# One of sixteen tiles' table rows taken by TensorE through node one-hots, with squares in place of the Gram product

**Trace summary.** How to read it: one execution, slowest core, us unless ns; L and a number is a source line. 1 busy time by engine, 2 the same in 40 slices (tenths; PEclk the granted TensorE clock), 3 DMA queues, 4 the chain that set the end, 5 groups by cost and what they waited for, 6 DMA issues and landing times.

```text
span 675.5 us, 9798 instructions
## 1 busy us (share of the span) xinstructions
PE 456.8 (68%) x2533; PEld 389.7 (58%) x2533; DVE 311.9 (46%) x687; ACT 105.4 (16%) x323; POOL 434.0 (64%) x538
## 2 busy tenths in 40 slices
PE   4886666557666756665565666565555699999984
PEld 4675444435544645554454545454444599999764
DVE  4644333343333343433343333334333477777786
ACT  2200000000000000000000000000000556666475
POOL 4777777777777777777777777777777233333500
PEclk9897777898798788778886766888877889999998
DMA  7654444334444333343433333432334157777303
GB/s 207 220 154 129 132 129 116 108 89 129 129 131 129 106 93 107 114 116 113 118 76 91 114 116 113 117 96 74 111 85 129 46 151 240 222 232 218 93 2 95
DMA packets 50002, 84.30 MB, mean 125 GB/s; under 512 B 12201, under 2 KB 25304, under 8 KB 49975
## 3 DMA queue, kind: packets, MB, share of 16 engines
q1 hardware_dynamic: 28690, 45.88, 21.0%
q0 software_dynamic: 13312, 27.29, 17.1%
q10 hardware_dynamic: 7973, 10.79, 4.7%
HBM read 63.82 MB, written 20.08 MB: 124 GB/s over the span
## 4 chain that ended last, share of the span: by engine, by line
POOL 54%; PE 18%; issue 18%; DMA 4%; DVE 4%; ACT 1%; POOLq 0%; SPq 0%; DVEq 0%; ACTq 0%
POOL res L608 40%; POOL work L608 13%; PE psH L811 7%; PE psC L811 7%; DMA res<-ytab,srci 2%; PE psH L678 1%; DVE res L1222 1%; DMA w1x<-in_L_gnn_W 1%; PE psX L707 1%; PE psT L876 1%; DMA ytab<-res 1%; PE psH L876 1%; DVE res L1224 0%; DMA work<-ytab,srci 0%; DVE res L1100 0%
## 5 line engine op out<-in xcount | busy, mean ns | idle before, releaser
L608 POOL DMA_INDIRECT res<-ytab,srci x300 | 284.3, 948 | 91.5 <-issue 90.3
L691 PE MATMUL psH<-w1e,work 128*128 128x256 f32 x200 | 74.2, 507 | 70.7 <-DVE res L1100 70.4
L608 POOL DMA_INDIRECT work<-ytab,srci x104 | 98.4, 946 | 31.8 <-issue 31.4
L1100 DVE TENSOR_TENSOR res<-psH,res 128x512 f32 (+1 forms) x50 | 34.6, 692 | 172.6 <-DMA res<-ytab,srci 171.3
L707 PEld LDWEIGHTS psX<-res 128*128 128x128 f32 x624 | 103.1, 235 | 6.9
L707 PE MATMUL psX<-res 128*128 128x128 f32 x624 | 102.1, 319 | 0.0
L691 PEld LDWEIGHTS psH<-w1e,work 128*128 128x128 f32 x200 | 45.5, 251 | 92.9 <-issue 71.7
L1185 DVE TENSOR_TENSOR work<-res,psX 128x512 f32<-128x512 f32 x103 | 70.6, 688 | 22.0 <-PE psC L811 13.8
L691 PE MATMUL psC<-w1e,work 128*128 128x256 f32 x100 | 38.2, 519 | 62.0 <-DVE work L1100 62.0
L633 POOL TENSOR_TENSOR agg<-agg,srci 128x64 f32 x104 | 32.3, 310 | 73.5 <-ACT srci L975 73.3
L691 PE MATMUL psT<-w1e,work 128*128 128x256 f32 x100 | 30.9, 435 | 50.0 <-DVE res L1100 50.0
(11 more groups left out here) (181 smaller groups left out, 464.7 us busy)
## 6 DMA issues: line engine op xcount, KB each, us to landing
work<-in_edge_attr SPq DMA_DIRECT2D x26, 512.0 KB, 4.6
spill<-work SPq DMA_DIRECT2D x26, 256.0 KB, 2.2
res<-spill SPq DMA_DIRECT2D x25, 256.0 KB, 3.4
res<-ytab,srci POOLq DMA_INDIRECT x300, 2.6
hot_dram<-hotb ACTq DMA_DIRECT2D x13, 256.0 KB, 2.9
hot_dram<-work ACTq DMA_DIRECT2D x13, 256.0 KB, 3.4
hotb<-hot_dram SPq DMA_DIRECT2D x13, 256.0 KB, 2.9
work<-hot_dram SPq DMA_DIRECT2D x13, 256.0 KB, 3.5
```

What stands on the lines that cost most here:

```text
L608: pool.indirect_dma_start(rows[:, j * F:(j + 1) * F], None, ytab, bass.IndirectOffsetOnAxis(ap=srci[:, j, g:g + 1], axis=0)).then_inc(gath ...
L691: last = pe.matmul(psP[q][:, b * 2 * F:(b + 1) * 2 * F], ea_cols(par, q, b), w1e[:, :, :].rearrange("p a f -> p (a f)"), start=True, stop= ...
L1100: dve.tensor_tensor(slot(i, par, q), psP[q][:, :], slot(i, par, q), ALU.add).then_inc(h_ready, 1)
```

**Starting point.**

- Profiled execution, device time: 677.29 us
- Its span: 675.5 us
- Busy share of the span: TensorE / VectorE / ScalarE / GpSimd: 68% / 46% / 16% / 64%
- Chain that ended last, by engine: GpSimd 54%, TensorE 18%, issue 18%, DMA 4%, VectorE 4%
- One-hot store `hot_dram<-hotb`, issue to landing: 2.9 us
- Edge loop, from the first table gather to the last: about 25 us to 528 us
- Second pass with its window sums: about 538 us to 635 us

**Computes.**

```python
h = jnp.concatenate([x[row], edge_attr], axis=1)
h = jax.nn.relu(_bn(h @ W1 + b1, g1, be1))             # mean and variance over all edges
s = jax.ops.segment_sum(h, col, num_segments=n)
cnt = jax.ops.segment_sum(jnp.ones((h.shape[0], 1), h.dtype), col, num_segments=n)
agg = jnp.where(cnt > 0, s / jnp.maximum(cnt, 1.0), 0.0)
h2 = jnp.concatenate([x, agg], axis=1)
h2 = jax.nn.relu(_bn(h2 @ W2 + b2, g2, be2))
out = jax.nn.relu(h2 @ Wl + bl)
# the kernel's result: _layernorm(x + out)
```

**Patch.** In cycles 2 to 21 GpSimd leaves out the gather of the first tile of the fourth group. The source numbers of these tiles are loaded on all partitions (`srcb`, 20 x 128 numbers), VectorE compares them with node numbers in four pieces (`NODECUT`, two buffers), and TensorE multiplies the 25 one-hots by the table's rows in SBUF and adds them to the group's PSUM. The Gram product leaves the edge loop: ScalarE squares three groups of each cycle, VectorE the fourth, and VectorE adds the squares up in PSUM; only the very last group still goes through the Gram product. The buffers of edge features and of target one-hots become single ones, the former loaded in two halves, and the counts' matmul moves by a cycle. `ysb`, `srcb` and the node numbers lie at the end of `res`, so the gathers of cycle 22 wait for the last node matmul. Some of TensorE's and ScalarE's Python loops become hardware loops.

```diff
+ROWS0 = 2
+ROWS1 = 22
...
-        eat = [work2[:, :, :].rearrange("p q e -> p (q e)"), work[:, 4:6, :].rearrange("p a f -> p (a f)")]
+        eat = work2[:, :, :].rearrange("p q e -> p (q e)")
+        sq = [work[:, 4, :], work[:, 5, :], work[:, 2, :]]
...
+        NODECUT = [(0, 7), (7, 13), (13, 19), (19, NT)]
+        nhot = [agg[:, H2 * P:H2 * P + 7 * P], agg[:, 3 * GF + H2 * XW:3 * GF + H2 * XW + 7 * P]]
...
             # gpsimd, gather(i, q)
+                if (i + 1) * KEEP * GF > TAB0 and q == 0:
+                    pool.wait_ge(nhot_used, len(NODECUT) * NR)
...
-                for j in range(TILES):
+                for j in range(1 if noded(i) and q == KEEP else 0, TILES):
...
             # tensor
-            def gram_step(i, par, q):
...
+            def node_rows(i, b):
+
+                t0, t1 = NODECUT[b]
+                pe.wait_ge(nhot_ready, len(NODECUT) * (i - ROWS0) + b + 1)
+                for t in range(t0, t1):
+                    last = pe.matmul(psP[KEEP][:, 0:F], nhot[b % 2][0:PN, (t - t0) * P:(t - t0 + 1) * P],
+                                     ysb[0:PN, t * F:(t + 1) * F], start=False, stop=(t == NT - 1))
+                last.then_inc(nhot_used, 1)
...
-            def edge_step(i, par, nth):
+            def edge_step(i, this_noded, last_noded):
                 for q in range(U):
-                    product(i, par, nth, q)
-                    gram_step(i - 1, 1 - par, q)
-                counts(i, par)
+                    product(i, q, this_noded and q == KEEP)
+                    if last_noded and q < 2:
+                        for b in (2 * q, 2 * q + 1):
+                            node_rows(i - 1, b)
+                    if q == 2:
+                        counts(i - 1)
...
             # scalar
+            def squares(i, q):
+
+                g = U * i + q
+                act.wait_ge(h_ready, g + 1)
+                if not first(i, q, U):
+                    act.wait_ge(sq_summed, g if q == 0 else g - U + 1)
+                act.activation(sq[q], resg(i, q), ACT.Square).then_inc(sq_ready, 1)
...
+            def edge_step(i, k=None, n=XP):
+                for q in range(KEEP):
...
+                    squares(i, q)
+                    if q == 0 and k is not None:
+                        x_product_out(k, n)
+                hot_out(i)
...
             # vector
+            def onehot_b(i, q):
 
                 g = U * i + q
+                if q == 0 and not first(i, 0, U):
+                    dve.wait_ge(cnt_ps, i)
+                    dve.wait_ge(hot_saved, 16 * i)
...
             # make_h, a noded cycle
+                if node and q == KEEP:
+                    h = slot(i, par, q)
+                    dve.wait_ge(nhot_used, len(NODECUT) * (i - ROWS0 + 1))
+                    dve.tensor_tensor(h[:, F:GF], psP[q][:, F:GF], h[:, F:GF], ALU.add)
+                    dve.tensor_copy(h[:, 0:F], psP[q][:, 0:F]).then_inc(h_ready, 1)
+                    return
...
+            def node_onehots(i, b):
+
+                n = len(NODECUT) * (i - ROWS0) + b
+                t0, t1 = NODECUT[b]
+                if not (isinstance(i, int) and n < 2):
+                    dve.wait_ge(nhot_used, n - 1)
+                dve.tensor_tensor(nhot[b % 2][0:PN, 0:(t1 - t0) * P].rearrange("p (t e) -> p t e", t=t1 - t0),
+                                  srcb[0:PN, bass.ds((i - ROWS0) * P, P)].unsqueeze(1).broadcast_to([PN, t1 - t0, P]),
+                                  nodeid[0:PN, t0:t1].unsqueeze(2).broadcast_to([PN, t1 - t0, P]), ALU.is_equal
+                                  ).then_inc(nhot_ready, 1)
...
+            def sum_sq(i, par, q):
+
+                g = U * i + q
+                if q < KEEP:
+                    dve.wait_ge(sq_ready, KEEP * i + q + 1)
+                    s = sq[q]
+                else:
+                    s = sq[0]
+                    dve.wait_ge(sq_summed, g)
+                    dve.tensor_tensor(s, slot(i, par, q), slot(i, par, q), ALU.mult).then_inc(sq_own, 1)
+                    dve.wait_ge(sq_own, i + 1)
+                if q < KEEP and not first(i, q, 1):
+                    dve.wait_ge(sq_summed, g)
+                dve.tensor_tensor(psX[:, :], s, psX[:, :], ALU.add).then_inc(sq_summed, 1)
...
-            def edge_step(i, par, nth):
+            def edge_step(i, par, nth, node):
+                for q in range(U):
+                    make_h(i, par, nth, q, node)
+                    if node and q < 2:
+                        for b in (2 * q, 2 * q + 1):
+                            node_onehots(i, b)
+                    if q < U - 1:
+                        onehot_b(i, q + 1)
+                    else:
+                        onehot_b(i + 1, 0)
+                    sum_h(i, par, q)
+                    if q == U - 1:
+                        place_counts(i)
+                    sum_sq(i, par, q)
```

More of the change, by code:

```diff
@@ L91, in gnn_kernel @@
         away = [work[:, 0, :], work[:, 1, :]]
-        folded = work[:, 3, 2 * F:3 * F]
+        folded = [work[:, 3, 2 * F:3 * F], work[:, 3, 3 * F:4 * F]]
         gdiag = work[:, 3, 3 * F:4 * F]
@@ L139, in tail @@
             return res[:, at:at + n]
+        ysb = tail(NT * F)
+        NR = ROWS1 - ROWS0
+        srcb = tail(NR * P)
+        nodeid = tail(NT)
+        TAB0 = at
         xt0 = tail(N)
-        ysb = tail(NT * F)
+        XT0 = at
         dsti = tail(TILES * NG)
@@ L191, in gnn_kernel, with noded @@
         xgt = [agg[:, (1 + k) * GF:(2 + k) * GF] for k in range(2)]
-        assert H2 * XW <= 512 and XLAST and XN % 2 == 0 and XN + 1 <= (NI * KEEP * GF - N) // (KEEP * GF) - 1
+        assert H2 * XW <= 512 and XLAST and XN % 2 == 0 and XN + 1 <= XT0 // (KEEP * GF) - 1
+        NODECUT = [(0, 7), (7, 13), (13, 19), (19, NT)]
+        nhot = [agg[:, H2 * P:H2 * P + 7 * P], agg[:, 3 * GF + H2 * XW:3 * GF + H2 * XW + 7 * P]]
+        assert ROWS0 % 2 == 0 and ROWS1 * KEEP * GF <= TAB0 and H2 * P + 7 * P <= 3 * GF and ROWS0 < XN < ROWS1
+        def noded(i):
+            return ROWS0 <= i < ROWS1
         psT = [pb(f"psT{i}", [P, 512]) for i in range(2)]
@@ L200, in gnn_kernel @@
         psP = [psH[0], psH[1], psT[0], psC[1]]
-        gram = psX[:, 0:F]
+        gram = psT[0][:, F:2 * F]
         negu = psX[:, 0:F].unsqueeze(1).broadcast_to([P, TILES, F])
@@ L214, in gnn_kernel @@
         s_src = sem("src_loaded")
+        s_node = sem("node_numbers_ready")
+        s_srcb = sem("src_rows_spread")
+        s_srcf = sem("src_rows_as_float")
+        nhot_ready = sem("node_onehots_ready")
+        nhot_used = sem("node_onehots_used")
         s_cols = sem("cols_loaded")
@@ L238, in gnn_kernel @@
         h_summed = sem("h_summed")
-        grammed = sem("gram_added")
+        sq_ready = sem("sq_ready")
+        sq_own = sem("sq_of_vector_ready")
+        sq_summed = sem("sq_summed")
         s_folded = sem("sums_folded")
@@ L254, in gnn_kernel @@
         slot_passed = sem("slot_passed")
-        hot_saved = [sem(f"hot_saved{p}") for p in range(2)]
+        hot_saved = sem("hot_saved")
         hot_back = [sem(f"hot_back{i}") for i in range(2)]
@@ L419, in _, with load_ea @@
             sp.dma_start(ytab[N:YROWS, :], zeros[0:YROWS - N, :]).then_inc(s_tab, 16)
[L421 to L425, removed]
+            def load_ea(i, half):
+                if not first(i, 0, U):
+                    sp.wait_ge(prod_ready, U * (i - 1) + 2 * half + 2)
+                at = slice(half * 4 * P, (half + 1) * 4 * P)
+                sp.dma_start(eat[:, at], ea[bass.ds(i, 1), :, at].rearrange("i p e -> (i p) e")
+                             ).then_inc(ea_loaded[half], 16)
             def spill_out(i, par):
@@ L430, in spill_out @@
                 sp.dma_start(spill[bass.ds(i, 1), :, :].rearrange("a p f -> (a p) f"), away[par]).then_inc(spilled[par], 16)
-            load_ea(0, 0)
+            for half in range(2):
+                load_ea(0, half)
             yv = ytab[0:N, :].rearrange("(p t) f -> p t f", t=NT)
@@ L446, in _ @@
                                  v[h * P:(h + 1) * P].rearrange("(p a) -> p a", a=1)).then_inc(s_nodein, 16)
-            load_ea(1, 1)
-            load_ea(2, 0)
-            with sp.Fori(0, NI // 2 - 2) as k:
-                for par in range(2):
[L452 to L456, removed]
+            for half in range(2):
+                load_ea(1, half)
+            sp.dma_start(srcb.bitcast(I32), src_rows.rearrange("k p -> (k p)").partition_broadcast(P)
+                         ).then_inc(s_srcb, 16)
+            with sp.Fori(0, NI // 2 - 1) as k:
+                for par in range(2):
+                    i = 2 * k + par
+                    load_ea(i + 2, 0)
+                    spill_out(i, par)
+                    load_ea(i + 2, 1)
             spill_out(NI - 2, 0)
@@ L507, in _ @@
             sp.wait_ge(spilled[0], 8 * NI)
-            for p in range(2):
-                sp.wait_ge(hot_saved[p], 8 * NI)
-            sp.wait_ge(cnt_ps, NI - 1)
```

(172 more changed lines are left out.)

10 lines of the change are left out of this document (5 added, 5 removed).

**Forecast.** The prediction took GpSimd's list of gathers to bound the kernel where the change acts. Twenty cycles at 19.2 us instead of 20.0 save 16 us, with little change in the tail: 662 us, 8 in 10 between 648 and 686.

**Outcome.** New time over old: 1.0054, so slower.

The kernel takes 680.05 us (median of ten runs, 678.62 to 682.69) against 677.12 us before: a ratio of 1.0054, 95% interval 1.0038 to 1.0071. The ratio is that of the means of the fast runs; two slow ones of the kernel before, of 709.63 and 815.43 us, are not in it. Twenty gathers of 1.25 us are gone, and the kernel is half a per cent slower. The profiled execution took 677.35 us with a span of 675.6 us, against 677.29 and 675.5 us before; the two traces therefore show where the expected 25 us went, and not the 2.9 us between the medians.

A forecast was written before the change was run, and what follows sets the result against it.

The forecast's parts named there:

- GpSimd's gathers bound the edge loop: Edge loop: GpSimd's list of gathers is the limit, 54% of the chain of waits; a sixteen-tile cycle lasts 20.0 us.
- Cycles 2 to 21 could run in 18.8 us: Edge loop: twenty gathers of 1.25 us fewer, 25.0 us; an average cycle taken as 19.2 us, so 16 us saved.
- The way to the other side: Edge loop: low clock through most node matmuls, loop 21 us, last gathers late, kernel 697 us; slower by over 2%: 0.21.
- VectorE near 18.5 us a cycle: VectorE in cycles 2 to 21: 16.5 us of work plus some 2 us for a store, just below GpSimd.
- a loop to TensorE: Cycles 2 to 21: VectorE and TensorE wait for each other around the node matmuls; TensorE's 0.76 clock lengthens some cycles.
- TensorE's 25 node matmuls at 6.6 to 11.9 us: TensorE per cycle: 25 node matmuls cost 6.6 to 11.9 us by clock, while sixteen Gram matmuls go.
- The tail changes little: After the edge loop's last cycles: little change claimed, no size given.

**Why the prediction was wrong.**

The main cause of the outcome is this. The change takes 20 gathers, 25 us, off GpSimd's list, which limits the edge loop, and the gathers that remain get 23 us longer. Of these, 18.9 us lie in 40 gathers beside VectorE's node one-hots, which read two operands from SBUF; 2.9 us lie beside window one-hots alone. With the node numbers moved from SBUF to PSUM, the one-hots as long as before and the sum of squares 32 of 512 columns shorter to make room, the changed kernel took 660.75 us instead of 680.05. With the one-hots alone added to the old kernel, as dead work, it took 698.94 us instead of 676.11.

Point by point:

- GpSimd's gathers bound the edge loop, before and after. This was right: GpSimd's waits beyond its 0.30 us of issue stay under 4 us in the whole loop of the changed kernel.
- "Cycles 2 to 21 could run in 18.8 us", 15 x 1.25, with 19.2 us taken for an average cycle: this term failed. It took the time of a gather from a kernel where only VectorE's short window one-hots had two inputs in SBUF, and gave VectorE's new work no effect on it. Gathers took 386.8 us for 384, not 364; from 60 to 300 us one ran every 1.33 us, which is 19.9 us for fifteen. With the node numbers in PSUM, and ScalarE's copies of the x product put ahead of its squares as well, a cycle did take 18.8 us, and the kernel 657.71 us against the 662 forecast. So where the gathers kept their old length, the loop came out as forecast.
- That 680.05 us lies in the range, 648 to 686 us, is luck. The way to the other side that the prediction gave, a low clock through most node matmuls, is not what happened.
- VectorE near 18.5 us a cycle (16.5 us of work, 2 us for a store), with a loop to TensorE: its work was less, 170.2 of 240 us, which is 14.2 us in 20. The loop was real and longer than estimated, 20.4 us in most cycles up to cycle 12, as ScalarE's copies of the x product stand behind its first square, and TensorE's x product behind them. The estimate had no ScalarE in it. It was not what cost the time: with the copies moved ahead of the squares and the one-hots left as they are, the kernel took 678.51 us. Once the node one-hots left the gathers alone, the same edit brought 3.0 us (657.71 after 660.75). GpSimd may run two cycles ahead, so it can ride over most of a slow loop of some ten cycles: it waited 3.7 us beyond its issue time in the changed kernel.
- TensorE's 25 node matmuls at 6.6 to 11.9 us: they took 7.0 us, near the lower end of the estimate. TensorE's granted clock was 0.76 to 0.80 of full speed on average in this stage.
- "The tail changes little": it gave back about 2 us. The last gather starts at 526.50 us instead of 528.34, the second pass at 538.36 instead of 538.46. The two fences below are from the timelines before and after, from the last addition to the first step of the statistics.

```profile
531.30 0.69 DVE L1100 TENSOR_TENSOR work<-psC,work 128x512 f32<-128x512 f32 x1 [3.25 <-DMA work<-ytab,srci]
...
532.05 0.49 PE L707 MATMUL psX<-work 128*128 128x128 f32 x2 [1.77 <-DVE work L1100]
...
533.92 0.29 DVE L1158 SCALAR_TENSOR_TENSOR work<-psX,ident 128x128 f32<-128x128 f32 x1 [1.92 <-PE psX L707]
```

```profile
529.26 0.69 DVE L1168 TENSOR_TENSOR work<-psC,work 128x512 f32<-128x512 f32 x1 [0.92 <-DMA work<-ytab,srci]
...
530.00 0.79 PE L831 MATMUL psT<-work 128*128 128x128 f32 x2 [1.02 <-DVE work L1168]
...
533.61 0.29 DVE L1281 SCALAR_TENSOR_TENSOR work<-psT,ident 128x128 f32<-128x128 f32 x1 [3.66 <-PE psT L832]
```

From addition to statistics it is 2.6 us before and 4.35 us after: the same short matmuls, sixteen records, run longer. The granted clock at them is 0.50, that is 1.2 GHz (529 to 534 us), where it was 1.00, 2.4 GHz (531 to 534 us before). Without the Gram product TensorE had less to do just before: it was busy for 5.3 of the 8 us from 520 to 528, where it was busy for all 8, and from 524.7 to 530.0 us it ran only two pairs of records of 0.6 us.

The sum that does hold, in GpSimd's list: 20 x 0.947 = 18.9 us of gathers and 5.5 us of issue less, 23 us of lengthening more, and some 2 us lost in the tail. That makes the two traces equal to within 1 us, as they are. The profiled execution of the changed kernel, 677.35 us, was faster than all ten timed ones; why the medians differ by 2.9 us, no trace shows.

The Trainium skill, page "SBUF — State Buffer", section "Who interferes with whom", states that a VectorE instruction with two SBUF inputs contends with a GpSimd instruction that reads SBUF, and that one with at most one SBUF input, outside its two-port modes, does not. The traces agree on both halves: 1.86 us for a gather beside the first kind, 0.94 us beside the second. The same section reports a probe in which `tensor_copy` stalled DMAs and `tensor_tensor` did not. For these indirect gathers the measurement differs and decides: 40 of them lost 18.9 us beside `tensor_tensor`.

**What to carry to other kernels.**

When an engine with idle time is given work, ask what the work touches that the limiting engine needs; VectorE was 46% busy, and 75 us of dead work on it still made the old kernel 22.8 us slower. With GpSimd's gathers as the limit, keep one input of VectorE's longer element-wise operations in PSUM where there is room: here 25 columns of PSUM were worth 19 us. That was measured in a kernel that gave up 32 columns of the sum of squares for them; a complete kernel with that gain is not shown. Starting such an operation just after a gather has begun, rather than just before, should spare the gather too; no run tried it. Look for engines whose minimum or median stays while the mean rises, and then for what runs beside the long ones, before trusting a chain of waits that shows another engine.

**What the runs showed of the hardware.**

- A gather that starts while a node one-hot with two SBUF inputs still has more than 0.13 us to run ends 0.82 us after that one-hot, and a gather alone takes 0.95 us. So it loses what is left of the one-hot, less about 0.13 us: beside the one-hot from 234.16 to 235.12 us the gather at 234.50 ends at 235.94. In the changed kernel all 40 gathers over 1.0 us beside a node one-hot fit this to 0.01 us. Such gathers are not slowed in proportion, they wait.
- A gather that has started first is not delayed: in the changed kernel those that started before the node one-hot that they met took 0.94 to 0.95 us, 37 of 37, and so did three that started within 0.02 us behind its start.
- So not each meeting costs the same. In the kernel with ScalarE's copies first, 56 gathers lost 26.5 us beside node one-hots, in the changed kernel 40 lost 18.9 us, with the one-hots as many and as long: where they fall in a gather is up to the rhythm of the loop. A quicker loop thus lost again in gathers what it won.
- Window one-hots of 0.42 us, with two SBUF inputs as well, cost far less: 2.9 us in 104 operations, in gathers that met no node one-hot. By that loss one of them can cost a gather at most 0.29 us, an estimate, and a node one-hot of 0.96 to 1.08 us up to 0.95.
- Two inputs are not the only case. VectorE's conversion of the source numbers, with one SBUF input and its result in SBUF, ran from 46.52 to 48.01 us, and the gather that had started at 46.36 us took 1.76 us.
- VectorE's one-hots took 983 ns with one input in PSUM and 989 ns with both in SBUF: PSUM cost it nothing.
